# A graph network's first edge layer: slot values turned from copied rows, in a changed order of the step

## What was changed

TensorE no longer computes the slot values by a second product of `re`. It transposes columns 0 to 127 of the rows after ScalarE has copied them from PSUM to SBUF. In TensorE's list `edge_layer(i, 1)` moves from ahead of `out_rows(i, 0)` to between the two `node_turn`, `edge_rows_out(i, 1)` comes after both, and the transposes follow the `out_rows` of their half. ScalarE's list is arranged to match.

```diff
             def edge_rows_out(i, h):
                 pe.wait_ge(re_ready[h], i + 1)
-                nc.tensor.matmul(e1[:, 1, :], m.MG1[:, 0:P], re[h][:, :], start=True, stop=True
-                                 ).then_inc(me_done[h], 1)
                 pe.wait_ge(xdT_ready[h], i + 1)
...
                 last.then_inc(rows_done[h], 1)
+
+            def slot_turn(i, h):
+
+                pe.wait_ge(rows_out[h], i + 1)
+                for j in range(ER):
+                    last = nc.tensor.transpose(e1[:, 1, j * P:(j + 1) * P], rows_s[h][:, j, 0:P], m.ident[:, :])
+                last.then_inc(me_done[h], 1)
...
                 y_turn(i, 1, y2_out, y2s, l3_done)
-                edge_layer(i, 1)
                 out_rows(i, 0)
+                slot_turn(i, 0)
                 if turn_next:
                     node_turn(i + 1, 0)
-                edge_rows_out(i, 1)
+                edge_layer(i, 1)
                 if turn_next:
                     node_turn(i + 1, 1)
+                edge_rows_out(i, 1)
                 out_rows(i, 1)
+                slot_turn(i, 1)
...
-            def edge_out(i, h):
+            def slot_out(i, h):
                 act.wait_ge(me_done[h], i + 1)
                 nc.scalar.activation(m.slots[:, bass.DynSlice((2 * i + h) * ET, ET)], e1[:, 1, :],
                                      ACT.Identity, bias=m.c[:, 0:1]).then_inc(slot_ready[h], 1)
+
+            def edge_out(i, h):
                 act.wait_ge(rows_done[h], i + 1)
                 reuse(act, rows_stored[h], 32 * i)
                 nc.scalar.activation(rows_s[h][:, :, :], e2[:, :, :], ACT.Copy).then_inc(rows_out[h], 1)
...
                 relu(i, 1, l3_done, m.scale[:, 2:3], m.beta[:, 1:2], r3, r3_ready)
+                slot_out(i, 0)
+                if turn_next:
+                    turn_out(i + 1, 0)
                 edge_relu(i, 1)
                 if turn_next:
-                    turn_out(i + 1, 0)
+                    turn_out(i + 1, 1)
                 edge_out(i, 1)
-                if turn_next:
-                    turn_out(i + 1, 1)
+                slot_out(i, 1)
```

## The computation

```python
def _gin_conv(h, src, dst, eps, W1, b1, W2, b2):      # three layers, 25000 edges
    agg = jax.ops.segment_sum(h[src], dst, num_segments=N_NODES)      # N_NODES = 50000, width 128
    z = (1.0 + eps) * h + agg
    return jax.nn.relu(z @ W1 + b1) @ W2 + b2
...
out = jnp.concatenate([x, h1, h2, h3], axis=-1) @ Wf + bf
x = _layernorm(x + out)
x = _layernorm(x + attention(x, edge_attr, src, dst))  # 8 heads, over each node's incoming edges
```

## Where the time went without the edit

| | |
|---|---|
| time, median of 3 (lowest, highest) | 2305.7 us (2302.08, 2308.51) |
| profiled execution: its time, its span | 2306.2 us, 2304.5 us |
| TensorE busy, whole span | 1939.2 us (84%) |
| VectorE, ScalarE, GpSimd busy | 1733.1, 1282.8, 1675.5 us |
| TensorE's mean granted clock | 0.921 |
| one step of the first phase, `out_rows(i, 0)` to `out_rows(i + 1, 0)`, 600.81 to 621.35 us | 20.54 us |

### Its profile

How to read it: one execution, slowest core, us unless ns; L and a number is a source line. 1 busy time by engine, 2 the same in 40 slices (tenths; PEclk the granted TensorE clock), 3 DMA queues, 4 the chain that set the end, 5 groups by cost and what they waited for, 6 DMA issues and landing times. The chain is left out here.

```text
span 2304.5 us, 50250 instructions
## 1 busy us (share of the span) xinstructions
PE 1939.2 (84%) x12179; PEld 1572.2 (68%) x12179; DVE 1733.1 (75%) x6173; ACT 1282.8 (56%) x2943; POOL 1675.5 (73%) x1677
## 2 busy tenths in 40 slices
PE   5887999999999999999466665777688888888885
PEld 4776888889999999999344444555455555555554
DVE  2665667677777777777577777999878888888885
ACT  2544555555555555565366665777655555555553
POOL 4666677777777777777477766777568888888885
PEclk9998999999999999999799996555599999999997
DMA  4879888788655665555477774555422222222220
GB/s 115 151 142 137 169 172 189 167 189 193 192 182 182 203 201 192 183 181 187 135 203 202 204 201 126 145 148 144 129 77 78 75 75 78 74 73 75 72 66 15
DMA packets 373968, 329.59 MB, mean 143 GB/s; under 512 B 95050, under 2 KB 286606, under 8 KB 373904
## 3 DMA queue, kind: packets, MB, share of 16 engines
q1 hardware_dynamic: 320052, 254.59, 41.5%
q0 software_dynamic: 50176, 73.50, 13.2%
q10 hardware_dynamic: 3696, 1.06, 0.2%
HBM read 136.63 MB, written 180.33 MB: 138 GB/s over the span
## 5 line engine op out<-in xcount | busy, mean ns | idle before, releaser
L982 POOL DMA_INDIRECT gs_l<-y_table,src_row x392 | 396.4, 1011 | 153.0 <-issue 95.0
L821 POOL DMA_INDIRECT gs<-in_x_dram,src_idx x196 | 199.7, 1019 | 131.1 <-issue 55.2
L1284 POOL DMA_INDIRECT out_dram<-fin_at,final_to x196 | 229.3, 1170 | 49.2 <-issue 49.2
L995 PE MATMUL pt_l<-ident,gs_l 128*128 128x128 f32 x392 | 109.2, 371 | 178.7 <-DMA gs_l<-y_table,src_row 176.8
L1268 POOL DMA_INDIRECT gs_at<-x_table,src_row x196 | 194.5, 993 | 75.2 <-issue 32.8
L832 POOL DMA_INDIRECT row_of_node<-slot_row,slot_to x196 | 193.5, 987 | 65.3 <-issue 65.0
L840 POOL DMA_INDIRECT src_row<-row_of_node,src_idx x196 | 196.7, 1003 | 59.7 <-issue 59.7
L825 POOL DMA_INDIRECT gd<-in_x_dram,dst_idx x196 | 188.9, 964 | 61.7 <-issue 61.7
L995 PEld LDWEIGHTS pt_l<-ident,gs_l 128*128 128x128 f32 x392 | 48.2, 172 | 254.1 <-issue 115.0
L787 DVE TENSOR_TENSOR u<-ob,cf 128x512 f32<-128x512 f32 x98 | 67.5, 689 | 192.6 <-PE ob L571 192.6
L550 PE MATMUL yb<-MG,r 128*128 128x128 f32 x1568 | 198.2, 282 | 0.0
(11 more groups left out here) (178 smaller groups left out, 5903.5 us busy)
## 6 DMA issues: line engine op xcount, KB each, us to landing
x_in<-in_x_dram SPq DMA_DIRECT2D x98, 256.0 KB
y_table<-y1s SPq DMA_DIRECT2D x98, 256.0 KB
y_table<-y2s SPq DMA_DIRECT2D x98, 256.0 KB
x_table<-x1s SPq DMA_DIRECT2D x98, 256.0 KB
out_dram<-fins SPq DMA_DIRECT2D x98, 256.0 KB
skip_in_l<-skip_rows SPq DMA_DIRECT2D x196, 128.0 KB
dst_wide<-dst_list SPq DMA_DIRECT2D x49, 256.5 KB
y_table<-rows_s SPq DMA_DIRECT2D x98, 128.0 KB
```

The lines of the kernel that those rows point to most:

```text
L821: nc.gpsimd.indirect_dma_start(out=gs[h][:, j, :], out_offset=None, in_=a["x"], in_offset=bass.IndirectOffsetOnAxis(ap=m.src_idx[:, col:co ...
L982: nc.gpsimd.indirect_dma_start(out=gs[q][:, j, :], out_offset=None, in_=src_table, in_offset=bass.IndirectOffsetOnAxis(ap=m.src_row[:, col ...
L995: last = nc.tensor.transpose(pt[q % 2][:, j * P:(j + 1) * P], gs[q][:, j, :], m.ident[:, :])
L1284: nc.gpsimd.indirect_dma_start(out=out, in_=fin[q][:, j, :], in_offset=None, out_offset=bass.IndirectOffsetOnAxis(ap=m.final_to[:, col:col ...
```

## Forecast, written ahead of the run

TensorE was taken to bound the first 49 steps; about +1.45 us a step, times 48, is 70 us, less an estimated 10 us given back, for a forecast of 2365 us, range 2332 to 2392.

## Measured

New time over old: 1.0372, so slower.

| | before | changed |
|---|---|---|
| time, median (lowest, highest) of 4 | 2307.11 us (2302.08, 2310.48) | 2393.65 us (2387.87, 2395.07) |
| span of the profiled execution | 2304.5 us | 2386.1 us |
| TensorE busy, whole span | 1939.2 us | 1943.5 us |

The changed kernel takes 1.0372 times as long (95% interval 1.0346 to 1.0399), 86.5 us more by the medians.

A forecast was written before the change was run, and what follows sets the result against it.

The forecast's parts named there:

- the wait at the end of a step: End of each step: TensorE idles 1.5 us while ScalarE copies half 1's rows after xT; 0.13 us of this returns.
- the second wait, in mid-step: Mid-step: the relu of half 1 stands behind the slot copy and xT of half 0, costing TensorE 0.5 us.
- The step is TensorE's: First 49 steps: TensorE bounds the kernel, busy 1000 of 1080 us, its instructions without a gap within a 20.54 us step.
- The transposes are cheaper than the product: Slot values, twice a step: two transposes of 0.22 us replace a 0.43 us product, saving 0.43 us a step.
- The sum: Per step: 1.5 + 0.5 - 0.13 - 0.43 = about +1.45 us, times 48 is 70 us.
- Some of it is given back: First phase: slower steps shrink waits for stores of y1s and for nearly full GpSimd, by an estimated 10 us.

The follow-up runs named there:

- e1: Not a run: the PSUM buffer of the kernel that takes the edge product in one half of its columns and the slot values in the other.

## Looking back

### Why the prediction was wrong

It forecast the direction and the wait at the end of a step, but put the time at 2365 us, with 2392 us as its upper end; the measured time was 2393.65 us. A rise of 59 us was forecast and 86.5 us came. The step of the reasoning that failed is the second wait, in mid-step. It was forecast as 0.5 us a step, because the relu of half 1 stands behind two copies in ScalarE's list. About 0.94 us came, and by another path: the edge product, which feeds this relu, waited for the slot copy of the other half, and ScalarE then stood idle until the product was made, in 48 waits of 48 (17.5 us). Over 48 steps the term was 21 us too small. A second term was put at nothing: the work right behind the gap at the end of a step ran 0.22 us slower than forecast, 11 us in all. Against these, 20 us were given back where 10 were forecast. From the forecast 59 us, 21 and 11 more and 10 less make the 82 us by which the phase grew in the trace.

**The main cause of the slowdown** is idle time of TensorE at the end of each of the first phase's steps. The new slot transposes of half 1 read rows that ScalarE copies only after `xT` of the next step, which in turn must wait for the last output product. The trace shows TensorE idle there for 59.3 us in 48 waits, or 1.40 us a step counted from start to start. With only the copy of the rows moved ahead of `xT` the kernel took 2326.05 us instead of 2393.65, and its excess over the kernel before fell from 86.5 to 24.5 us. With the product in place of the transposes, in the same late order, it took 2341.45 us, so neither the late copy nor the new order in itself costs this time; the order is dear because the transposes depend on the copy.

Point by point (the first products, `xT` by `W1_0`, open a step, and the source transposes, of the gathered source rows, come right behind them; costs are distances between starts):

- *The step is TensorE's.* Right for the steady steps. With both waits repaired and only the shorter work left, a step fell from 20.54 to 20.30 us. That 0.43 us less work gave only 0.24 us is because the first slot transposes then wait for a relu: they start 0.31 us after the output products ahead of them (through at 639.52, start at 639.83 us). In the whole kernel no gain is told from nothing (2297.47 against 2301.60 us, ratio 0.9966 to 1.0001).
- *The transposes are cheaper than the product.* Right in a busy stream: 0.22 us for two transposes (634.32 to 634.54 us with the copy moved ahead), against 0.43 us for a product.
- *1.5 us of idle time at the end of a step, of which 0.13 us returns.* The idle time was nearly right: 1.40 us, which is 0.26 us until `xT` starts, 0.50 us until the copy of the rows starts (and not the 0.60 us that the profile gives a copy) and 0.64 us until the transposes start. But behind it the two transposes took 0.46 us rather than 0.22, and the pair of first products 1.82 us (665.83 to 667.65) rather than 1.72 (634.54 to 636.26 where there is no gap). From the last output product to the source transposes it is 1.40 + 0.46 + 1.82 = 3.68 us, and before it was 1.87 (610.57 to 612.44): +1.81 us where the prediction's terms give 1.5 + 0.22 - 0.13 = 1.59. The row of the kernel before:

```profile
612.44 0.38 PE L581 MATMUL e<-ident,gs 128*128 128x128 f32 x2
```

- *0.5 us in mid-step, for a relu that stands behind the slot copy and `xT`.* Wrong in its path and too small. The edge product ahead of the relu waits for the slot copy of half 0, since both use one `e1`, and the prediction had TensorE ready for this product at once. It started 0.48 us late (657.75 us instead of 657.27). ScalarE was through with `xT` at 658.1 us and then stood idle for 0.37 us before the relu, so what held the relu up last was the late product and not the two copies ahead of it in ScalarE's list. With the product on time those would have held it until 658.1 us, which is the wait that the prediction had priced; no run has this by itself. The rows' products, which need the relu, waited another 0.29 us behind the last transposes; the two products after the gaps took 0.51 and 0.53 us instead of 0.43. Together 0.95 us, the 0.94 us of the stretch. The wait is in the program's text (`edge_layer` waits for `slot_ready` of the other half) and was read past. With the mid-step alone put back the kernel took 2358.81 us, 34.8 us less than the changed kernel (its excess fell from 86.5 to 57.2 us).
- *The sum.* The two removed slot products cost 0.87 us a step. In their place come the transposes of half 0, 0.22 us in mid-step, and those of half 1, which the 1.81 us of the end hold already. So 1.81 + 0.94 + 0.22 - 0.87 = 2.10 us, and the traces have 22.65 - 20.54 = 2.11. The prediction had 1.45.
- *Some of it is given back.* Right, and it was more than forecast: 48 x 2.11 = 101 us, while the phase grew by 81.7 us between its first and last first product (1135.6 against 1053.9 us). Nearly all of it came early: of the 46 distances between first products from about 77 us on, the first 20 took 472.3 us before and 496.0 us now, 1.2 us more each, and the last 26 took 534.1 and 588.9 us, the full 2.11 us more each. Of the 20 us, 14.1 are TensorE's waits for the copies that wait for stores of `y1s`: 46.3 us before and 32.2 us now. Some 5 to 8 us, by an estimate, are the clock. The windows view, from 80 to 480 us, shows it for the kernel before and the changed one: the mean granted clock was 0.95 and is 0.97, and 400 us times the missing 0.05 and 0.03 is an estimated 20 and 12 us of lost time (by windows of 40 us from 80 to 440 us, 19 and 14).

```profile
80.00:480.00 400.00, 354.91 (x2590) 322.79 (x2589) 259.17 (x1019) 198.68 (x400) 268.14 (x266) 0.95 0.84 164
```

```profile
80.00:480.00 400.00, 342.32 (x2469) 303.14 (x2468) 245.26 (x967) 191.41 (x381) 246.88 (x253) 0.97 0.83 156
```

That the fewer waits for stores come from the slower pace fits the six traces (before, changed and the four variants), one of each, roughly: by length of step, TensorE waited for those copies 43.1 us (20.30 us a step), 46.3 (20.54), 44.5 (20.91), 34.9 (21.34), 31.8 (22.07) and 32.2 us (22.65, the changed kernel). It was not tested by itself, and no run shows a share of GpSimd in what was given back.

The mid-step shows what one PSUM buffer for two halves costs: `e1` takes the edge product in one half of its columns and the slot values in the other. `e1` holds 2 x 256 float32 a partition, 2 KiB. The Trainium skill, "PSUM — Partial Sum Buffer", section "Terms", says that a bank is 2 KiB of a partition and that TensorE's write and ScalarE's read of one bank at once are an error. So by that page the edge product may not write its half of `e1` while the slot copy reads the other half, and an order that puts the two next to each other must wait. The trace shows only that the program's own wait does this: the product starts after the copy, with 0.32 us idle for it, 48 times. What an overlap would do no run here shows.

### What to carry to other kernels

When an operation is replaced by a cheaper one that reads something else, find in every list where that other thing is made, and what stands ahead of it there. Here 0.22 us of saved work on TensorE per half hung on a copy that was free where it stood and cost 1.4 us a step behind a wait for the end of the step; one moved line took the excess over the kernel before from 86.5 to 24.5 us. Moving two uses of one buffer next to each other is a second such place: list the waits of the moved instruction itself, not only those of its consumer.

### What the runs showed of the hardware

An idle gap on TensorE cost more here than its length. Directly behind the 1.40 us the same two transposes took 0.46 us instead of 0.22, and the pair of first products 1.82 us instead of 1.72, at a granted clock of 1.00 in both stretches. The timelines of the weight loads show a part of this. In the changed kernel the first load for the first products starts with the product, at 665.83 us, after 0.26 us in which it waited for nothing that the profile shows. With the copy of the rows moved ahead it starts at 634.43 us, 0.11 us before the product at 634.54.

```profile
665.83 0.30 PEld L542 LDWEIGHTS chain<-xT,W 128*128 128x128 f32 x2 [0.26 <-issue]
```

```profile
634.43 0.30 PEld L542 LDWEIGHTS chain<-xT,W 128*128 128x128 f32 x2
```

The Trainium skill, "TensorE: Matmul & The Clock Gate", in its opening table, says that TensorE pulls weight loads ahead of matmuls in flight, and that ScalarE's queue is strictly first in, first out. The second trace agrees with the former, with its 0.11 us. In the changed kernel the load did not run ahead, although two transposes were in flight from 665.37 us, and why is not shown. The latter fits the copy of the rows, whose input had been ready since about 660.6 us and which stayed behind `xT` until 664.73.

GpSimd waited 155.4 us for the source transposes in the changed kernel and 49.0 us before. That was an effect of the longer step and not its cause: with the rows copied first it was 56.1 us again, though nothing in GpSimd's list had changed.
